# Last attention of a three-stage block: register products apart, main products and projection by column chunk

**Trace summary.** How to read it: one execution, slowest core, us unless ns; L and a number is a source line. 1 busy time by engine, 2 the same in 40 slices (tenths; PEclk the granted TensorE clock), 3 DMA queues, 4 the chain that set the end, 5 groups by cost and what they waited for, 6 DMA issues and landing times.

```text
span 249.4 us, 5805 instructions; the slowest of 8 cores (246.0 to 249.4 us)
## 1 busy us (share of the span) xinstructions
PE 222.4 (89%) x2131; PEld 178.2 (71%) x2131; DVE 181.6 (73%) x610; ACT 157.6 (63%) x429; POOL 104.4 (42%) x130
## 2 busy tenths in 40 slices
PE   0675999999999999999999996399889999999695
PEld 0434688888878888888887874388458888859663
DVE  2458738997888989998897874475954989617903
ACT  2234449898888889888889852078776413552210
POOL 0110408978998628946044233104950430520400
PEclk9996799999999999999999999689999999999957
DMA  5999552014250362212000002200000000000000
GB/s 142 265 256 281 166 126 74 14 39 131 59 158 3 104 193 67 66 63 66 4 0 4 4 0 55 84 3 0 0 3 0 0 3 0 0 4 0 3 0 21
DMA packets 7875, 15.33 MB, mean 61 GB/s; under 512 B 1440, under 2 KB 4768, under 8 KB 7840
## 3 DMA queue, kind: packets, MB, share of 16 engines
q1 hardware_dynamic: 7840, 14.89, 21.7%
HBM read 14.75 MB, written 0.13 MB: 60 GB/s over the span
## 4 chain that ended last, share of the span: by engine, by line
PE 60%; DVE 16%; ACT 8%; POOL 5%; issue 5%; DMA 4%; SPq 1%; POOLq 0%; DVEq 0%
PE psT L1567 9%; PE psOK L1506 8%; PE psOK L1514 8%; PE psOK L1581 6%; PE psS L1551 5%; DMA X<-x 4%; PE psS L1764 4%; DVE arena L1305 3%; PE psT L1764 2%; PE psOK L1602 2%; PE psOK L1589 2%; DVE stat L947 2%; POOL arena L578 2%; PE psOK L1764 2%; PE psT L1483 2%
## 5 line engine op out<-in xcount | busy, mean ns | idle before, releaser
L749 ACT ACTIVATE arena<-arena 128x256 f32<-128x256 f32 x112 | 55.4, 500 | 0.7 <-DVE arena L1055 0.7
L1055 DVE CUSTOM_DVE_ANT_0 arena<-psS,arena 128x256 f32<-128x256 f32 x128 | 46.5, 419 | 4.5 <-issue 4.5
L543 POOL TENSOR_TENSOR cl<-arena,ch 128x1024 fp32r<-128x1024 f32 x8 | 19.5, 2432 | 37.5 <-DVE ch L1001 37.5
L757 ACT COPY arena<-psT 128x512 f32<-128x512 f32 x64 | 33.6, 577 | 2.2 <-PE psT L1567 2.1
L1567 PE MATMUL psT<-cst,arena 128*128 128x128 f32 x256 | 33.3, 273 | 0.5 <-ACT arena L757 0.5
L1567 PEld LDWEIGHTS psT<-cst,arena 128*128 128x128 f32 x256 | 29.3, 140 | 3.1 <-ACT arena L757 0.8
L597 POOL TENSOR_TENSOR arena<-arena,cst 128x256 f32<-128x256 f32 x16 | 9.9, 616 | 34.0 <-DVE arena L1061 33.8
L1483 PE MATMUL psT<-cst,arena 128*128 128x128 f32 x32 | 7.1, 388 | 17.9 <-DVE arena L959 17.9
L749 ACT ACTIVATION_READ_ACCUMULATOR arena<-arena 128x1 f32 x112 | 21.5, 192 | 0.0
L1581 PE MATMUL psOK<-arena 128*32 128x128 f32 x512 | 20.6, 279 | 0.0
L1514 PE MATMUL psOK<-wvh,ch 128*128 128x256 f32 x64 | 19.9, 312 | 0.0
(11 more groups left out here) (240 smaller groups left out, 579.4 us busy)
## 6 DMA issues: line engine op xcount, KB each, us to landing
arena<-ctx_tail SPq DMA_DIRECT2D x8, 512.0 KB, 5.0
win_then_head<-mask_head SPq DMA_DIRECT2D x8, 384.0 KB, 3.4
arena<-mask_tail SPq DMA_DIRECT2D x8, 256.0 KB, 6.6
X<-x SPq DMA_DIRECT2D x4, 256.0 KB, 7.1
win_then_head<-winT SPq DMA_DIRECT2D x1, 1024.0 KB, 14.0
arena<-wqkv SPq DMA_DIRECT2D x1, 768.0 KB, 6.1
late_weights<-woutT SPq DMA_DIRECT2D x1, 512.0 KB, 17.0
arena<-wq SPq DMA_DIRECT2D x1, 256.0 KB, 6.0
```

The costliest lines, as they stand in the source:

```text
L543: pool.tensor_tensor(cl[h][:, :, :], ctx_t[h], ch[h][:, :, :].bitcast(F32), ALU.subtract).then_inc(cl_ready, 1)
L749: act.activation(SM[g % 2][:, k, :], SM[g % 2][:, k, :], ACT.Exp, bias=least(g, k), scale=-1.0, accum_out=sums[:, g % 4, k:k + 1]).then_in ...
L757: act.copy(PT[g % 2][:, 2 * h:2 * h + 2].rearrange("p k t q -> p (k t q)"), psT[h][:, :]).then_inc(pt_ready, 1)
L1055: dve.tensor_tensor_reduce(SM[g % 2][:, k, :], ps_s[k][:, TAIL * (g % 2):TAIL * (g % 2) + TAIL], msk_b[s % 2][:, TAIL * j:TAIL * j + TAIL] ...
```

**Timings so far.**

- time before, median of 3: 251.88 us
- profiled execution, its time: 251.18 us
- profiled execution, span of the slowest core (core 5): 249.4 us
- spans of the eight cores: 246.0 to 249.4 us
- granted TensorE clock of the cores, mean: 0.948 to 0.965
- share of the span: PE, DVE, ACT, POOL: 89%, 73%, 63%, 42%
- register tile's transpose ends, on core 5: 234.57 us
- last instruction of VectorE starts, on core 5: 246.77 us

**Computes.**

```python
def masked_attn(tok_mask):
    key_mask = jnp.concatenate([jnp.ones((Bx, REG), bool), tok_mask], axis=1)
    l = jnp.where(key_mask[:, None, None, :], logits, -jnp.inf)
    a = jax.nn.softmax(l, axis=-1)
    return jnp.einsum('bhqk,bkhd->bqhd', a, v)
x_pos = masked_attn(pos)
x_neg = masked_attn(~pos)
reg_out = (x_pos[:, :REG] + x_neg[:, :REG]) * 0.5
tok_out = jnp.where(pos[:, :, None, None], x_pos[:, REG:], x_neg[:, REG:])
out = jnp.concatenate([reg_out, tok_out], axis=1).reshape(Bx, Nx, Cx)
return out @ W_proj + b_proj
```

**Modification.** The register rows' products are issued right behind the register tile's transpose, into half a bank of psS, with two transposes of the identity ahead and four behind. VectorE's work on them follows its scaling of the last pairs. The main products of a column chunk go to a pair of banks of their own, one bank for each sequence, and signal by chunk. VectorE evicts each chunk in three operations, the third of which finishes the register rows in place, and the projection waits for each chunk by itself. The transposes of the identity ahead of the projection are 3 instead of 9.

```diff
--- before.py
+++ after.py
@@ -293,7 +293,9 @@
         ps_sim = psOK[:, :].rearrange("p (b s) -> p b s", b=B)
         ps_simq = bank[3][:, GT:GT + OWN_B]
         ps_p3 = [psT[0][:, :], psT[1][:, :], bank[3]]
-        ps_pv3 = [psO, psK]
+        ps_pv3 = [t[:, :].rearrange("p (b n) -> p b n", b=OWN_B)[:, :, 0:P].rearrange("p b (a q) -> p b a q", a=2)
+                  for t in (psOK, psS[1])]
+        ps_reg3 = psS[0][:, :].rearrange("p (b n) -> p b n", b=OWN_B)[:, :, D:D + RR].rearrange("p b (g q) -> p b g q", q=REG)
 
 
         x_in = [sem(f"x_in{g}") for g in range(NT // 2)]
@@ -350,6 +352,7 @@
         least3_off, pn3_ready = sem("least3_off"), [sem(f"pn3_ready{k}") for k in range(3)]
         sum3_step, t3_mm, pt3_ready, pv3_mm, e3_step, o3_ready = (sem(n) for n in (
             "sum3_step", "t3_mm", "pt3_ready", "pv3_mm", "e3_step", "o3_ready"))
+        reg3_mm, reg3_step = sem("reg3_mm"), sem("reg3_step")
         proj_mm, out_ready, out_done = sem("proj_mm"), sem("out_ready"), sem("out_done")
 
         def wait(eng, s, value):
@@ -406,7 +409,8 @@
         CONV_ORDER = (0, 2, 1, 3)
         CONV_POOL, CONV_DVE = 1, (0, 2, 3)
         WARM = 56
-        WARM_3 = 9
+        WARM_REG = (2, 4)
+        WARM_3 = 3
 
 
         TILES_3 = ((RR, slice(PAIRS, TILES3)), (P, slice(0, PG)), (P, slice(PG, PAIRS)))
@@ -1445,25 +1449,26 @@
                                   ALU.mult).then_inc(pn3_ready[k], 1)
 
 
-            o = psOK[:, :].rearrange("p (b n) -> p b n", b=2)
-            main = o[:, :, 0:D].rearrange("p b (c a q) -> p b c a q", c=NC, a=2)
-            regs = o[:, :, D:D + RR].rearrange("p b (g q) -> p b g q", q=REG)
-            dst = O3.rearrange("p c b q -> p b c q")
+            dve.wait_ge(qg_step, 5)
+            dve.wait_ge(reg3_mm, 1)
+            dve.tensor_tensor(rg, ps_reg3, hsel32[:, :].rearrange("p (b g) -> p b g", b=2).unsqueeze(3).broadcast_to(
+                [P, 2, NC * HC, REG]), ALU.mult).then_inc(reg3_step, 1)
+            dve.wait_ge(reg3_step, 1)
+            dve.tensor_reduce(rg2, rg.rearrange("p b (c h) q -> p (b c) q h", c=NC), AX.X, ALU.add).then_inc(reg3_step, 1)
+            dve.wait_ge(reg3_step, 2)
+            dve.tensor_scalar(rg2, rg2, 0.5, None, ALU.mult).then_inc(reg3_step, 1)
+
             rg2_ = rg2.rearrange("p (b c) q -> p b c q", b=2)
-            dve.wait_ge(pv3_mm, 1)
-            dve.tensor_scalar(e3, main[:, :, :, 0, :], par_of[:, 0:1], None, ALU.mult).then_inc(e3_step, 1)
-            dve.wait_ge(qg_step, 5)
-            dve.tensor_tensor(rg, regs, hsel32[:, :].rearrange("p (b g) -> p b g", b=2).unsqueeze(3).broadcast_to(
-                [P, 2, NC * HC, REG]), ALU.mult).then_inc(e3_step, 1)
-            dve.wait_ge(e3_step, 2)
-            for par in range(2):
-                dve.scalar_tensor_tensor(dst[:, par], main[:, par, :, 1, :], par_of[:, 1:2], e3[:, par],
+            for c in range(NC):
+                dve.wait_ge(pv3_mm, c + 1)
+                dve.tensor_scalar(e3[:, :, c, :], ps_pv3[c][:, :, 0, :], par_of[:, 0:1], None, ALU.mult).then_inc(e3_step, 1)
+                dve.wait_ge(e3_step, 2 * c + 1)
+                dve.scalar_tensor_tensor(O3[:, c, :, :], ps_pv3[c][:, :, 1, :], par_of[:, 1:2], e3[:, :, c, :],
                                          ALU.mult, ALU.add).then_inc(e3_step, 1)
-            dve.tensor_reduce(rg2, rg.rearrange("p b (c h) q -> p (b c) q h", c=NC), AX.X, ALU.add).then_inc(e3_step, 1)
-            dve.wait_ge(e3_step, 5)
-            dve.tensor_tensor(rg2_, rg2_, dst[:, :, :, 0:REG], ALU.add).then_inc(e3_step, 1)
-            dve.wait_ge(e3_step, 6)
-            dve.tensor_scalar(dst[:, :, :, 0:REG], rg2_, 0.5, None, ALU.mult).then_inc(o3_ready, 1)
+                dve.wait_ge(e3_step, 2 * c + 2)
+                dve.wait_ge(reg3_step, 3)
+                dve.scalar_tensor_tensor(O3[:, c, :, 0:REG], O3[:, c, :, 0:REG], 0.5, rg2_[:, :, c, :],
+                                         ALU.mult, ALU.add).then_inc(o3_ready, 1)
 
             dve.wait_ge(proj_mm, 1)
             dve.wait_ge(x2b_ready, 1)
@@ -1914,28 +1919,38 @@
                     mm = pe.transpose(ps_p3[(2, 0, 1)[k]][:, at:at + rows],
                                       P3[0:rows, j, :, :].rearrange("p a k -> p (a k)"), ident[0:rows, 0:rows])
                 mm.then_inc(t3_mm, 1)
+                if k == 0:
+
+                    for _ in range(WARM_REG[0]):
+                        pe.transpose(ps_p3[0][:, 0:P], ident, ident)
+                    pe.wait_ge(pt3_ready, 1)
+                    pe.wait_ge(s3_read, 3)
+                    for c in range(NC):
+                        for par in range(OWN_B):
+                            own = slice(S * par, S * par + S)
+                            mm = pe.matmul(ps_reg3[:, par, HC * c:HC * c + HC, :].rearrange("p g q -> p (g q)"), V3[own, P * c:P * c + P],
+                                           PT3[own, PAIRS, HC * REG * c:HC * REG * (c + 1)], start=True, stop=True)
+                    mm.then_inc(reg3_mm, 1)
+                    for _ in range(WARM_REG[1]):
+                        pe.transpose(ps_p3[0][:, 0:P], ident, ident)
 
 
             for c in range(NC):
 
                 pe.wait_ge(pt3_ready, c + 2)
                 for par in range(OWN_B):
-                    ps = ps_pv3[par]
-                    rows = slice(S * par, S * par + S)
+                    own = slice(S * par, S * par + S)
                     for g in range(4):
                         j = 4 * c + g
-                        pe.matmul(ps[32 * g:32 * g + 32, P * c:P * c + P], V3[rows, 32 * j:32 * j + 32],
-                                  PT3[rows, j, :], start=True, stop=True)
-                    n = HC * REG
-                    mm = pe.matmul(ps[:, D + n * c:D + n * c + n], V3[rows, P * c:P * c + P],
-                                   PT3[rows, PAIRS, n * c:n * c + n], start=True, stop=True)
-            mm.then_inc(pv3_mm, 1)
+                        mm = pe.matmul(ps_pv3[c][32 * g:32 * g + 32, par, :, :].rearrange("p a q -> p (a q)"),
+                                       V3[own, 32 * j:32 * j + 32], PT3[own, j, :], start=True, stop=True)
+                mm.then_inc(pv3_mm, 1)
 
 
             for _ in range(WARM_3):
                 pe.transpose(ps_p3[0][:, 0:P], ident, ident)
-            pe.wait_ge(o3_ready, 1)
             for c in range(NC):
+                pe.wait_ge(o3_ready, c + 1)
                 mm = pe.matmul(bank[0][:, 0:D], O3[:, c, :, :].rearrange("p a q -> p (a q)"),
                                wp_s[:, c, :], start=(c == 0), stop=(c == NC - 1))
             mm.then_inc(proj_mm, 1)
```

**After the run.** The kernel now needs 2.6% less time.

The changed kernel takes 245.66 us (median of 4 runs, 245.1 to 246.68) against 252.25 us for the kernel before in the same comparison. The ratio is 0.974, with a 95% interval of 0.969 to 0.979. Disturbed runs are left out of all ratios here. In the profiled execution the slowest core's span is 243.3 us (core 2), where it was 249.4 us, and its mean granted clock 0.970, where it was 0.952.

A forecast was written before the change was run, and what follows sets the result against it. The last ten microseconds, a chain nothing overlaps, were taken as the bound. Savings of 2.3 + 1.35 + 0.2 us, less up to 0.8, or near 6 us with the clock kept (45%), gave 247.4 us, range 245.2 to 249.3.

The forecast's parts named there:

- The saving of the restructuring with the clock unchanged: Last-attention chain: 2.3 + 1.35 + 0.2 = 3.85 us, less up to 0.8 us of delay: 3.1 to 3.9 us saved.
- the register rows' four pieces of 0.57 us: Register rows' products in the last chain: four pieces of 0.57 us, 2.3 us in all, removed from the chain.
- the main products stay at four times 0.58 us: Main products in the last chain: claimed to remain four times 0.58 us after the change.
- 1.35 us for shorter and partly hidden evictions: VectorE's 2.2 us before the projection: three short operations per chunk, 0.85 us, the first chunk's hidden; 1.35 us saved.
- 0.2 us for the projection: Projection of 1.74 us: half runs while the second chunk is evicted; counted as 0.2 us saved.
- Register products about 1.2 us long in the idle stretch: TensorE's 1.60 us idle stretch ahead of the transposes: register products fill about 1.2 us at full clock, with six extra transposes.
- the 0.8 us of delay: Ahead of the main transposes: up to 0.8 us lost if four extra transposes run at the low clock and delay them.
- The clock kept on the slowest core until the products are done: Fuller work ahead of the transposes may keep the clock at 1.00 through the main products; given 45%.
- a saving near 6 us: With the clock kept, transposes, products and projection take about half: some 1.0 + 1.1 + 0.4 us more saved.
- the doubt about the register products: In the idle stretch: register products stream only 40 columns and may not count for much in keeping the clock.
- Chunks apart, each evicted in three short operations: VectorE's seven operations, 2.2 us, become three per chunk, an estimated 0.85 us; the first chunk's hide behind the second's products.
- a case with the clock kept and one without: Whole kernel: saving near 6 us with the clock kept, given 45%, or 3.1 to 3.9 us with it unchanged.

**Why the prediction was right, and which of its steps was wrong.**

Predicted were 247.4 us, with 245.2 to 249.3 us as the range and 94% for faster. Measured were 245.66 us, 2.6% less than before. The direction holds, and the time is in the range, near its low end.

The main cause: in the last attention nothing ran beside TensorE's and VectorE's chain, and the change takes 6.1 us out of it, from the first transpose of the main attention weights to the end of the projection: 10.56 us on the slowest core before, 4.44 us after. It has two parts that overlap. The larger is the restructured chain: without the six filling transposes, and with the clock at 0.50 in the products though not in the projection, the same stretch took only 5.03 us, and an estimate for the low clock throughout is 5.7 us. Within it TensorE's products count most. They took 4.68 us before and 1.43 us here: the register rows' products are moved ahead, and the main products of the two sequences now stand next to each other. Regrouping them in the kernel before, and nothing else, brought the 4.68 us down to 2.45 us. The other part is the clock: filling the idle stretch ahead of the transposes in the kernel before, and nothing else, cut the stretch from 10.56 to 7.53 us where the clock was then kept to the end.

- **The saving of the restructuring with the clock unchanged, "3.1 to 3.9 us": too small (4.9 to 5.5 us), and the step that failed.** The register rows' four pieces of 0.57 us were rightly taken off the chain, but the prediction held that the main products stay at four times 0.58 us. They do not: they take two times about 0.7 us at the low clock, and two times 0.45 us at the full one. The cause is the order. In the kernel before, register products stood between the main products of the two sequences. With those regrouped by kind alone, and banks, waits and place unchanged, all products took 2.45 us instead of 4.68 us at the low clock, and the kernel 0.988 of the time before (0.985 to 0.991). The two sequences' products use different halves of TensorE's rows, and side by side they take 0.38 us where one alone takes 0.35 us at full clock. The main products here are tiles of 64 by 32 and the register ones of 64 by 128. The Trainium skill, page "TensorEngine Tiling (Array Packing)", section "Key Properties", says both that different tiles can run in parallel and that changing the tiling mode drains TensorE. The traces agree with both, by 0.38 against 0.35 us and by 1.53 against 2.85 us for the same products grouped and alternating; how much each contributes, and that the drain and not another effect of the alternation is the cause, was not isolated. The evictions and the projection gave more than was counted too: from the end of the products to the end of the projection it was 3.98 us before and 1.91 us without the six fillers, 2.1 us less, where the prediction had 1.35 us for shorter and partly hidden evictions and 0.2 us for the projection. Part of that is the clock, back at about 1.00 for that projection; the 0.2 us for running half of the projection early were not worked out from anything.
- **Register products about 1.2 us long in the idle stretch: mis-sized.** They take 0.64 us, again side by side, and the fillers behind them end before GpSimd is done. So the 0.8 us of delay that was taken off the sum did not come.
- **The clock kept on the slowest core until the products are done, which would make "a saving near 6 us", given 45%: it came, and the total is right by luck.** All eight cores kept 1.00 to the end of the projection in the profile. Without the six fillers, four of the eight lost it, so the doubt about the register products was right, and the fillers answer it. But the sum behind the 6 us put the clock's part too high in the restructured chain (2.5 us, where the stretch was 4.44 us with the fillers and at most 5.03 us without them, 0.6 us apart, and 1.3 us apart by the estimate for the low clock throughout) and the restructuring's too low; the two errors cancelled. The prediction halved the durations with the clock. The eight transposes went only from 1.97 to 1.22 us, and the main products of both chunks from 1.43 to 1.01 us, 0.4 us where it had 1.1 us; at either clock the second chunk's products wait for ScalarE's copy of the transposed weights.
- **Chunks apart, each evicted in three short operations: about right, but the first chunk's evictions hide only in part.** They were put at 0.85 us for a chunk, and the second chunk's begin 0.85 us after the first's. They were to hide behind the second chunk's products, which at full clock end 0.45 us after the evictions began, so that about half stays on the chain. With the chunks joined again the stretch is 5.43 us instead of 4.44 us, on every core.
- **The time: too careful by 1.7 us.** It lay between a case with the clock kept and one without, weighted by 45% for the clock, which came, and with a clock term that was too large. With the clock lost on four of the eight cores the restructured kernel took 246.8 us, and not the 248 to 249 us that the sum gave for the clock unchanged.

**What to carry to other kernels.**

When a chain has nothing beside it, look at the order of TensorE's small products first: group those that use the same shape of tile, and put products on different halves of the rows next to each other. Here that alone, without moving any work, gave 1.2%. Then fill TensorE's idle stretches ahead of such a chain, and price what the clock gives on the chain as it will be after the change: it was worth 3.0 us on the long chain and 0.6 us, at an estimate 1.3 us at most, on the short one.

**What the runs showed of the hardware.**

- The same idle stretch does not end the same on every core. In the kernel before, each core idled 1.60 us ahead of the transposes. On core 5 the clock was at 0.50 from the transposes on, while core 1 kept 1.00 through them and fell during the products, at about 239.1 us, though TensorE's only idle stretch in between was 0.11 us. The clocks of all cores have to be compared, as the slowest sets the time.
- The length of a pause alone does not tell whether the clock falls. With alternating products, 2.85 us long, the clock fell on five of eight cores in a pause of 1.09 us ahead of the projection. With the same products grouped, 1.53 us long, a pause of 1.10 us left it at 1.00 on all eight, and with the chunks of the changed kernel joined even 1.48 us did. These are one profiled execution of each kernel; that what ran before the pause makes the difference is likely and was not isolated.
- The low clock does not double every duration: 16 merged main products took 0.68 us at 0.50 and 0.45 us at 1.00, and nine transposes of the identity, which wait for nothing, 2.18 and 1.20 us. The eight main transposes took 1.97 and 1.22 us, but four of them need the pairs that VectorE had scaled only 0.5 us after the first began, so the 1.22 us hold some waiting.
